# Attention loop: the context's low part formed by GpSimd, probabilities scaled by a one-tensor operation

### What does this kernel compute?

```python
q, k, v = (_dequant_matmul(hidden_states, qw, sc)...)   # 32 query heads, 8 key/value heads, 128 wide
q = _apply_rope(q, cos, sin); k = _apply_rope(k, cos, sin)
k = jnp.repeat(k, rep, axis=1); v = jnp.repeat(v, rep, axis=1)
scores = jnp.einsum('bhqd,bhkd->bhqk', q, k) / math.sqrt(HD)
scores = jnp.where(causal[None, None], scores, jnp.finfo(scores.dtype).min)
attn = jax.nn.softmax(scores, axis=-1)
ctx = jnp.einsum('bhqk,bhkd->bhqd', attn, v)
return _dequant_matmul(ctx, qw_o, scales_o)
...
x = x + _L0_attn_ref(_layernorm(x, axis=-1), ...)
x = x + _L0_xattn_ref(_layernorm(x, axis=-1), ...)
x = x + _L0_ffn_ref(_layernorm(x, axis=-1), ...)
```

### What does the change do?

After ScalarE's rounding copy of `pv` into `ctx_hi`, ScalarE makes a second, plain copy into a new SBUF buffer `ctx_raw`; GpSimd subtracts `ctx_hi` from it, where VectorE subtracted `ctx_hi` from `pv`. There is one `ctx_raw`, so its next copy waits for the subtraction before. The next product into `pv` waits for the second copy alone. The scaling of the probabilities on GpSimd has the inverse sum as a per-partition scalar instead of a broadcast second tensor.

```diff
+low_max, ctx_raw = sb("low_max", [P, len(TILES)]), sb("ctx_raw", [P, S])
...
@@ ScalarE
                             act.activation(ctx_hi[:, hp, b * S:(b + 1) * S], pv[:], ACT.Copy).then_inc(hi_done, 1)
+                            due(act, lo_done, pv_c.at(g, j * B + b))
+                            act.activation(ctx_raw[:], pv[:], ACT.Copy).then_inc(raw_done, 1)
@@ VectorE
-                        if i in LO_AT:
-                            b = LO_AT[i]
-                            due(dve, hi_done, pv_c.at(g, j * B + b + 1))
-                            dve.tensor_tensor(ctx_lo[:, hp, b * S:(b + 1) * S], pv[:],
-                                              ctx_hi[:, hp, b * S:(b + 1) * S].bitcast(F32),
-                                              ALU.subtract).then_inc(lo_done, 1)
@@ GpSimd
+            def low(g, j, b):
+                c = slice(b * S, (b + 1) * S)
+                due(pool, raw_done, pv_c.at(g, j * B + b + 1))
+                pool.tensor_tensor(ctx_lo[:, j % 2, c], ctx_raw[:], ctx_hi[:, j % 2, c].bitcast(F32),
+                                   ALU.subtract).then_inc(lo_done, 1)
...
-                        pool.tensor_tensor(prob[:, k % PROBS, 0:w], prob[:, k % PROBS, 0:w],
-                                           inv_total[:, n:n + 1].to_broadcast([P, w]),
-                                           ALU.mult).then_inc(norm_done, 1)
+                        pool.tensor_scalar(prob[:, k % PROBS, 0:w], prob[:, k % PROBS, 0:w], inv_total[:, n:n + 1],
+                                           None, ALU.mult).then_inc(norm_done, 1)
                     if has_q:
                         rope_q(lead_c.at(g, j + 1), tile_c.at(g, (j + 1) * len(TILES)))
                     if j == 1 and not last:
                         rope_mul(kv_acc, k_swapped, (g + 2) * 2, k_mul)
+                    low(g, j, 0)
                     for n in SPARED:
                         add_spare(g, j, n, at)
+                    low(g, j, 1)
@@ TensorE
-                                due(pe, hi_done, pv_c.at(g, j * B + b))
-                                due(pe, lo_done, pv_c.at(g, j * B + b))
+                                due(pe, raw_done, pv_c.at(g, j * B + b))
```

More of the change, by code:

```diff
@@ L317, in attention_loop @@
         ctx_hi, ctx_lo = sb("ctx_hi", [P, 2, TOK], F32R), sb("ctx_lo", [P, 2, TOK], F32R)
-        low_max = sb("low_max", [P, len(TILES)])
+        low_max, ctx_raw = sb("low_max", [P, len(TILES)]), sb("ctx_raw", [P, S])
         total, inv_total = sb("total", [P, len(TILES)]), sb("inv_total", [P, len(TILES)])
@@ L334, in attention_loop @@
         k_swapped, k_mul, kT_ready = sem("k_swapped"), sem("k_mul"), sem("kT_ready")
-        zeroed, spare_added = sem("zeroed"), sem("spare_added")
+        zeroed, spare_added, raw_done = sem("zeroed"), sem("spare_added"), sem("ctx_raw_done")
         n_units = sum(len(slot_units(j, False)) for j in range(REP))
@@ L545, in emit @@
                     units = slot_units(j, last)
-                    hp = j % 2
                     for i in range(PLACES):
```

### What does the profiler show before the change?

How to read it: one execution, slowest core, us unless ns; L and a number is a source line. 1 busy time by engine, 2 the same in 40 slices (tenths; PEclk the granted TensorE clock), 3 DMA queues, 4 the chain that set the end, 5 groups by cost and what they waited for, 6 DMA issues and landing times. The chain is left out here.

```text
span 1790.7 us, 21054 instructions
## 1 busy us (share of the span) xinstructions
PE 1586.8 (89%) x6880; PEld 1046.3 (58%) x6880; DVE 1356.7 (76%) x2078; ACT 914.7 (51%) x1686; POOL 578.1 (32%) x463
## 2 busy tenths in 40 slices
PE   4899999999999999999999988767899767888999
PEld 3466666666666666666666655465455446445444
DVE  7688788788788788788788867586578578678881
ACT  3345455455455455455554453233458776567630
POOL 2246346446446446446446444210110100000000
PEclk9999999999999999999999999979889855898999
DMA  5001101101102102101101000050634200000121
GB/s 183 24 25 59 36 25 59 36 24 59 36 24 59 36 24 59 36 25 59 36 24 48 24 25 23 18 190 37 129 74 69 91 1 1 1 36 1 47 77 41
DMA packets 30963, 84.20 MB, mean 47 GB/s; under 512 B 6006, under 2 KB 7304, under 8 KB 30600
## 3 DMA queue, kind: packets, MB, share of 16 engines
q1 hardware_dynamic: 30856, 82.87, 15.8%
HBM read 70.27 MB, written 12.58 MB: 46 GB/s over the span
## 5 line engine op out<-in xcount | busy, mean ns | idle before, releaser
L518 DVE SCALAR_TENSOR_TENSOR acc<-pj,sc_o,acc 128x1024 f32<-128x1024 f32 x232 | 293.8, 1278 | 89.4 <-PE pj L649 86.1
L628 POOL TENSOR_TENSOR prob<-prob,inv_total 128x512 f32<-128x512 f32 (+3 forms) x256 | 189.6, 745 | 385.4 <-DVE inv_total L560 385.4
L518 DVE SCALAR_TENSOR_TENSOR q_acc<-pj,sc_q,q_acc 128x1024 f32<-128x1024 f32 x224 | 286.2, 1278 | 34.5 <-PE pj L649 29.3
L649 PE MATMUL pj<-ctx_hi,w_o 128*128 128x512 f32 x528 | 237.1, 449 | 25.5 <-ACT spare L407 12.3
L649 PE MATMUL pj<-zT_hi,w_q 128*128 128x512 f32 x512 | 225.6, 441 | 4.0 <-PEq L81 3.1
L649 PE MATMUL pj<-ctx_lo,w_o 128*128 128x512 f32 x528 | 207.9, 394 | 0.0
L461 ACT ACTIVATE prob<-ps,low_max 128x512 f32<-128x512 f32 (+3 forms) x256 | 134.1, 526 | 144.4 <-DVE low_max L553 144.3
L649 PE MATMUL pj<-zT_lo,w_q 128*128 128x512 f32 x512 | 204.5, 399 | 0.0
L703 PE MATMUL ps<-kT,qT 128*128 128x512 f32 (+3 forms) x512 | 185.7, 445 | 10.5 <-ACT prob L461 10.5
L727 PE MATMUL pv<-probT,v 128*128 128x512 f32 (+3 forms) x512 | 169.5, 433 | 0.0
L649 PEld LDWEIGHTS pj<-ctx_hi,w_o 128*128 128x128 f32 x528 | 99.1, 188 | 110.5 <-DVE acc L518 43.0
(11 more groups left out here) (338 smaller groups left out, 3141.0 us busy)
## 6 DMA issues: line engine op xcount, KB each, us to landing
raw_o<-in_w_o SPq DMA_DIRECT2D x33, 512.0 KB, 3.6
raw_q<-in_w_q SPq DMA_DIRECT2D x32, 512.0 KB, 3.6
x_ring<-qk_kept SPq DMA_DIRECT2D x64, 128.0 KB, 5.1
ln_x<-in_x SPq DMA_DIRECT2D x8, 512.0 KB, 6.9
raw_kv<-in_w_k SPq DMA_DIRECT2D x8, 512.0 KB, 3.6
raw_kv<-in_w_v SPq DMA_DIRECT2D x8, 512.0 KB, 4.6
x<-in_x SPq DMA_DIRECT2D x8, 512.0 KB, 6.6
x_kept<-x SPq DMA_DIRECT2D x8, 512.0 KB, 2.9
```

What stands on the lines that cost most here:

```text
L518: dve.scalar_tensor_tensor(out=dst, in0=pj[slot][:], scalar=scale, in1=dst, op0=ALU.mult, op1=ALU.add).then_inc(evac_v, 1)
L628: pool.tensor_tensor(prob[:, k % PROBS, 0:w], prob[:, k % PROBS, 0:w], inv_total[:, n:n + 1].to_broadcast([P, w]), ALU.mult).then_inc(norm ...
L649: ins = pe.matmul(pj[slot][:, b * S:(b + 1) * S], lhs, part[:, b * S:(b + 1) * S], start=n == 0, stop=n == 1)
```

### How long did it take before?

| | |
|---|---|
| median of 3 runs | 1796.05 us (1792.18 to 1804.22) |
| span of the profiled execution | 1790.7 us |
| mean granted TensorE clock | 0.948 |
| TensorE busy, whole span | 1586.8 us (89%) |
| VectorE busy | 1356.7 us (76%) |
| ScalarE busy | 914.7 us (51%) |
| GpSimd busy | 578.1 us (32%) |
| stretch 100 to 1080 us (attention loop), 980 us | TensorE 932.82, VectorE 786.25, ScalarE 498.51, GpSimd 489.56 us; clock 1.00 |

### What happened to the run time?

Slower: a run takes 1.9% more time than it did.

The changed kernel takes 1832.02 us in the median (1831.4 to 1833.46, 4 runs), beside 1795.57 us for the kernel before in the same sessions (1792.18 to 1804.22): ratio 1.019, 95% interval [1.0167, 1.0214]. It is 36.5 us slower.

The account below looks back on a forecast made before the run. The prediction took TensorE to bound the attention loop. VectorE's relief -10 us, cheaper GpSimd scaling -8 us and ScalarE's delay +6 us made about -12 us: 1784 us, range 1768 to 1800 us.

Parts of the forecast that it names:

- the strongest way to the other side: GpSimd's probability scaling: one-tensor form 0.5 us slower per 512-wide tile, twice a head, about 1820 us; slower by over 1%: chance 0.10.
- about 0.8 us: GpSimd's scaling of a 512-wide tile of probabilities: estimated time in the one-tensor form, 0.25 us less than 1.04 us.
- the gain of 8 us: TensorE's wait for GpSimd's scaling once a head: 0.25 us less over 32 heads, about 8 us gained.
- The rival's own price of +32 us: GpSimd's scaling 0.5 us slower per 512-wide tile, twice a head on the path: +32 us instead of -8.
- -10 + 32 + 6 us: VectorE's relief -10 us, slower one-tensor scaling on GpSimd +32 us, ScalarE's delay in each group's second head +6 us.
- 0.3 us a head from VectorE's relief, about 10 us: Output-unit evictions at place 13: without VectorE's low part, TensorE's 0.56 us wait shrinks by 0.3 us, over 32 heads.
- 32.6 us a head: Attention loop: the TensorE time that one head was said to take, with TensorE busy nearly everywhere.
- the slack behind the second subtraction: The head's second low part, at place 19, was said to have slack behind it, so no gain was booked.
- the one raw buffer: Second head of each group: ScalarE's second raw copy waits for GpSimd's first subtraction, 0.9 us x 7, about 6 us lost.

### Why was the prediction wrong?

The forecast was 1784 us, a gain of about 12 us; the kernel took 1832.02 us, 36.5 us more than before. The outcome that it named as the strongest way to the other side, a one-tensor scaling slower by about 0.5 us for a 512-wide tile, is the one that happened.

**The main cause is the slower scaling of the probabilities on GpSimd.** A 512-wide tile takes 1564 ns in the one-tensor form and 1041 ns in the broadcast two-tensor form. The kernel before with nothing but this form changed took 1822.32 us, 24.1 us more than its own runs of before; with the form on the 512-wide tiles alone (two of eight) it took 1822.9 us. So the cost is the first tile of each batch row, which TensorE waits for. In 960 us of the attention loop TensorE's matmuls stood idle for scaled tiles for 2.9 us (8 times) before and for 27.2 us (56 times) with the slower form. GpSimd's busy time as a sum was not what cost.

**The step that failed first: "about 0.8 us" for the one-tensor form, and with it the gain of 8 us.** It was extrapolated from the finding that a broadcast operand (1041 ns) was cheaper than a second real tensor (1267 ns), so that a missing one would be cheaper still. The measurement says 1564 ns. With a constant in the instruction instead of the per-partition scalar it was 1492 ns, so the scalar is 72 ns of the 523 ns, and the operation itself the rest. The Trainium skill, "GPSIMD Engine Reference", section 4.1, calls one-input operations "roughly line-rate". The traces here differ for these float32 tiles: the one-tensor form took 2.5 ns an element (320 ns for 128 elements, 1244 to 1564 ns) against 1.67 ns for the broadcast form (214 ns, 827 to 1041 ns), and the measurement decides. The rival's own price of +32 us was too high, since it took both waits in full: of two waits of 0.5 to 0.6 us a head 0.70 us a head arrived in the time. Its terms, -10 + 32 + 6 us, also come to 1824 us and not to the 1820 us that it gave.

**The second step that failed: 0.3 us a head from VectorE's relief, about 10 us.** With the low part moved to GpSimd and the scaling as before, three heads of each group were 34.36, 33.11 and 33.80 us long, against 34.37, 33.13 and 33.79 us before: the gain is nil. The forecast took a wait of 0.56 us in TensorE's weight loads for idle time of TensorE and left 0.3 us of it to be won behind the product with V. The buffer did come 0.31 us earlier. But the matmuls had no idle time there: the next output unit's second matmul started 1.10 us after the start of that product before and 1.08 us after it in the changed kernel, and from output unit 13 to the next product with V it was 4.01 us in both. The product with V covered the whole wait. The forecast's 32.6 us a head was likewise the shortest of the four heads; the others take 33.1 to 34.4 us.

**A smaller step that failed: the slack behind the second subtraction.** The forecast booked nothing for it. With the low part moved, no matmul waited for it in 960 us of the loop. But behind the last head the output projection waited 2.64 us for GpSimd's last subtraction, where it waited 1.15 us for a weight before. In the kernel with the low part moved and nothing else the granted clock was 0.50 for the 5.5 us behind this wait, against 1.00 before, and the work from there to the end of the loop took 2.1 us longer. With two raw buffers the same wait came without the lower clock.

**What was right: the one raw buffer.** The forecast gave 0.9 us in the second head of each group, 6 us in all. With the move alone that head was 33.42 us instead of 32.58 us, 0.84 us, and ScalarE waited 3.17 us for the buffer; a second raw buffer brought it back to 32.56 us and the attention loop to within 1.3 us of its old length. In the whole change, a second buffer gained nothing (1831.48 us): there GpSimd with the slow scaling runs without a break from the rotation of K into the next head, and the same microsecond moved from the second head to the third.

**What stays open.** The kernel with nothing but the low part moved took 1808.1 us, 9.9 us more, and in its profile the loop is 9.6 us longer, counted from its first copy of the query product. With two buffers its loop was 1.3 us longer, and the kernel was still 0.36% [0.16, 0.56] slower, about 7 us. In all profiles of changed kernels the stretch behind the loop is longer, 637.6 to 642.9 us against 630.4 us in the one profile of before. The instructions there are the same; the granted clock of TensorE differs in short stretches, for example 0.59 in the changed kernel's 1448.5 to 1464 us against 0.74 in the matching 1413 to 1425 us before. The profiled execution of before is also at the quick end of its runs (1792.18 to 1804.22 us), so the true difference is smaller than those 7 to 12 us. The kernels with nothing but the scaling changed have it too, so the move of the low part is not needed for it. Why the clock falls at other moments was not tried.

### What carries over to other kernels?

On GpSimd, don't take an operand away in the hope that the operation gets cheaper: time the very form, type and width, or look for a row of it, since here the form with fewer operands took half as long again. Before a wait of a weight load is booked as a gain, look at the matmul rows of the same place: where they have no idle time, the wait costs nothing. Where work moves to an engine with idle time on average, find the place where its queue has none; here that was the end of the head with the rotation of K, and a spare buffer helped only while the engine could still catch up. Look at the last round of a loop by itself as well, since nothing follows there that could cover a wait.

### What did the runs show of the hardware?

- GpSimd, float32 in SBUF, 128x512: one-tensor operation with a per-partition scalar 1564 ns, with a constant 1492 ns, two-tensor with a broadcast second operand 1041 ns, with two real tensors 1284 ns. For 128x128 the first and third take 715 and 510 ns.
- The means of the 512-wide scaling were the same whether VectorE had the subtraction or not: 1564 ns in the one-tensor form, 1041 ns in the broadcast form. VectorE's evictions stayed at 1277 to 1282 ns with GpSimd busy for 32% or for 41% of the span.
- Behind the 512-wide float32 product with V, the second matmul of the next output unit started 1.08 to 1.10 us after the product's start, whether its first matmul started 0.45 or 0.76 us after it. In the first case the weight loads show a gap of 0.24 us between the unit's first two; behind the 384-wide product that gap is 0.13 us.
- After a wait of 2.64 us TensorE was granted a clock of 0.50 (1.2 GHz) for 5.5 us in the kernel with nothing but the low part moved, and matmuls of 512 columns started 0.43 us apart instead of 0.23 us. After the same wait in the kernel with two raw buffers the clock was 1.00 (2.4 GHz).
